# An LSTM step on one core: one chain for both halves of the hidden state, the cell by a scan, gates in the order f, g and i, o

**Profiler page.** The page is one execution under the profiler, slowest core; times in us unless marked ns, Lnnn a source line. Parts: engine busy times, 40 slices in busy tenths (PEclk is TensorE's granted clock), DMA queues, the critical chain, the costliest instruction groups (busy, mean ns, idle before and its releaser), DMA issues.

```text
span 2141.1 us, 106551 instructions
## 1 busy us (share of the span) xinstructions
PE 1776.9 (83%) x38880; PEld 1643.3 (77%) x38880; DVE 1751.4 (82%) x14735; ACT 892.4 (42%) x6147; POOL 5.7 (0%) x8
## 2 busy tenths in 40 slices
PE   7888888888888888888888888888888888888875
PEld 7777777777777777777777777777777777777774
DVE  6888888888888888888888888888888888888887
ACT  3444444444444444444444444444444444444444
POOL 1000000000000000000000000000000000000000
DMA  2000000000000000000000000000000000000000
GB/s 80 0 0 0 0 0 0 0 0 0 0 0 0 0 0 0 0 0 0 0 20 0 0 0 0 0 0 0 0 0 10 0 0 0 0 0 0 0 9 4
DMA packets 1717, 6.58 MB, mean 3 GB/s; under 512 B 416, under 2 KB 672, under 8 KB 1568
## 3 DMA queue, kind: packets, MB, share of 16 engines
q1 hardware_dynamic: 1696, 6.30, 0.8%
HBM read 4.20 MB, written 2.10 MB: 3 GB/s over the span
## 4 chain that ended last, share of the span: by engine, by line
PE 57%; DVE 38%; issue 4%; DMA 0%; POOLq 0%; POOL 0%; SPq 0%; ACT 0%; DVEq 0%
PE gate_ps L180 30%; PE gate_ps L186 21%; DVE chain_ps L386 13%; DVE prods L380 9%; DVE chain_ps L373 8%; PE xw_ps L192 6%; DVE h_parts L397 5%; DVE acts L391 3%; PE gate_ps L174 1%; PE gate_ps L172 0%; DMA wh_sb<-w_h 0%; POOLq L48 0%; DVE w_max L297 0%; POOL w_top L154 0%; SPq L134 0%
## 5 line engine op out<-in xcount | busy, mean ns | idle before, releaser
L180 PE MATMUL gate_ps<-h_parts,w_lo 128*128 128x2 f16 x16368 | 795.3, 168 | 349.6 <-DVE h_parts L397 349.6
L180 PEld LDWEIGHTS gate_ps<-h_parts,w_lo 128*128 128x128 f16 x16368 | 650.5, 106 | 463.6 <-DVE h_parts L397 460.9
L267 ACT ACTIVATE acts<-chain_ps 128x8 f32<-128x8 f32 x2048 | 363.4, 177 | 1153.8 <-DVE chain_ps L373 1062.4
L186 PE MATMUL gate_ps<-h_parts,w_hi 128*128 128x4 f16 x16368 | 633.6, 166 | 0.0
L373 DVE TENSOR_REDUCE chain_ps<-gate_ps 128x8 f32<-128x16 f32 x2048 | 373.2, 182 | 297.8 <-PE gate_ps L186 201.6
L192 PE MATMUL xw_ps<-x_sb,wx_sb 128*128 (+1 forms) x2016 | 594.8, 402 | 6.9 <-DVE wx_sb L293 6.9
L186 PEld LDWEIGHTS gate_ps<-h_parts,w_hi 128*128 128x128 f16 x16368 | 570.2, 104 | 0.0
L192 PEld LDWEIGHTS xw_ps<-x_sb,wx_sb 128*128 128x128 f32 x2016 | 511.5, 322 | 9.7 <-DVE wx_sb L293 6.9
L273 ACT ACTIVATE o_gate<-acts 128x2 f32<-128x2 f32 x2048 | 400.0, 195 | 0.0
L386 DVE SCALAR_TENSOR_TENSOR chain_ps<-prods 128x2 f32<-128x2 f32 x2048 | 346.2, 169 | 35.2
L397 DVE TENSOR_TENSOR h_parts<-o_gate,chain_ps 128x2 f16<-128x2 f32 x2048 | 320.2, 156 | 45.8
(11 more groups left out here) (31 smaller groups left out, 109.4 us busy)
## 6 DMA issues: line engine op xcount, KB each, us to landing
x_sb<-x_p SPq DMA_DIRECT2D x1, 1984.0 KB, 10.8
wx_sb<-w_x SPq DMA_DIRECT2D x1, 1024.0 KB, 5.2
wh_sb<-w_h SPq DMA_DIRECT2D x1, 1024.0 KB, 6.9
out_p<-out_sb SPq DMA_DIRECT2D x1, 1020.0 KB, 3.9
out_p<-out_sb SPq DMA_DIRECT2D x1, 512.0 KB, 2.7
out_p<-out_sb SPq DMA_DIRECT2D x1, 448.0 KB, 2.5
out_p<-out_sb SPq DMA_DIRECT2D x1, 68.0 KB, 1.6
x_sb<-x_p SPq DMA_DIRECT2D x1, 64.0 KB, 4.9
```

The costliest lines, as they stand in the source:

```text
L180: pe.matmul(step_ps(p, m)[:, g, 0, :], w_tile(w_lo, m, g, k), h, start=False, stop=False, skip_group_check=True)
L186: mm = pe.matmul(step_ps(p, m)[:, g, 0:2], w_tile(w_hi, m, g, k), h, start=False, stop=(k == M - 1), skip_group_check=True)
L267: act.activation(acts[:, p, m, 0:4, :], sums[m], ACT.Tanh, scale=unscale_reg)\
```

**Starting point.**

| what | value |
|---|---|
| median of 3 runs | 2143.8 us (2143.21 to 2143.99) |
| the profiled execution | span 2141.1 us, first to last instruction (its own time is not recorded; the timed runs beside it took 2143.21 to 2143.99 us) |
| the profiled execution's granted TensorE clock | 1.000 |
| PE busy | 1776.9 us (83%), 38,880 matmuls |
| DVE busy | 1751.4 us (82%), 14,735 instructions |
| ScalarE (ACT) busy | 892.4 us (42%), 6,147 instructions |
| chain that ended last | PE 57%, DVE 38%, issue 4% |
| mean of one: L386 new cell, L397 high part of h, L391 kept cell | 169, 156, 154 ns |
| mean of one: L278 tanh of the cell, L273 opening of o | 157, 195 ns |
| L192 input product in one step, two of them / one alone | 0.62 / 0.40 us |

**Computes.**

```python
# x: (2, 1024, 256), h0: (2, 256), Wx and Wh: (256, 1024), b: (1024,), all float32
xW = jnp.einsum('ntd,dg->ntg', x, Wx) + b
c0 = jnp.zeros_like(h0)
def step(carry, xw_t):
    prev_h, prev_c = carry
    a = xw_t + prev_h @ Wh
    i = jax.nn.sigmoid(a[:, :Hdim])
    f = jax.nn.sigmoid(a[:, Hdim:2 * Hdim])
    o = jax.nn.sigmoid(a[:, 2 * Hdim:3 * Hdim])
    g = jnp.tanh(a[:, 3 * Hdim:])
    next_c = f * prev_c + i * g
    next_h = o * jnp.tanh(next_c)
    return ((next_h, next_c), next_h)
_, hs = jax.lax.scan(step, (h0, c0), jnp.swapaxes(xW, 0, 1))
return x + jnp.swapaxes(hs, 0, 1)
```

**Change tried.** Both halves go through every DVE and ScalarE instruction together, with one semaphore where there were two. The gates are sorted into three PSUM banks, f, g with i, and o, which PE finishes in this order, and each has a tanh of its own. Only f keeps two columns of sums, added on DVE; for g, i and o the high weights are loaded once for the high part of h and once for the low part, both summed in PSUM. The new cell comes from one scan over three elements for each of the four lanes: g (kept in two places), i and the carried cell. The opening of o goes from ScalarE to DVE. PSUM and h's parts are no longer doubled, so PE waits for the readers before it puts the next input in. The widening of the input product moves from u = 14 to u = 0 of the next group, and a fifth cut copies the parts of g to a second place.

```diff
-GATES = [2, 0, 1, 3]
-O, I, F, G = range(4)
+GATES = [2, 1, 3, 0]
+O, F, G, I = range(4)
+G_AGAIN = 4
+SLOTS = 5
...
-        xw_sb = sb("xw_sb", [P, R, C, U, X_PARTS, B], BF16)
+        xw_sb = sb("xw_sb", [P, R, M, SLOTS, U, X_PARTS, B], BF16)
...
-        h_parts = sb("h_parts", [P, 2, M, 2, B], F16)
+        h_parts = sb("h_parts", [P, M, 2, B], F16)
         h_ring = sb("h_ring", [P, U, M, B])
-        acts = sb("acts", [P, 2, M, 5, B])
-        o_gate = sb("o_gate", [P, 2, M, B])
-        prods = sb("prods", [P, 2, M, 2, B])
+        tanh_f = sb("tanh_f", [P, N])
+        tanh_o = sb("tanh_o", [P, M, B])
+        o_gate = sb("o_gate", [P, M, B])
+        c_half = sb("c_half", [P, N])
+        scan_in = sb("scan_in", [P, N, 3, 2])
         out_sb = sb("out_sb", [P, LAG + T, M, B])
...
-        gate_ps = [[bank(f"gate_ps{p}{m}") for m in range(M)] for p in range(2)]
-        chain_ps = [bank(f"chain_ps{m}") for m in range(M)]
+        f_bank = bank("f_ps")
+        gi_bank = bank("gi_ps")
+        o_bank = bank("o_ps")
+        f_sum_bank = bank("f_sum_ps")
+        c_bank = bank("c_ps")
+        tanh_c_bank = bank("tanh_c_ps")
         xw_ps = bank("xw_ps")
-        sums = [chain_ps[m][:, 0:4 * B] for m in range(M)]
-        cell = [chain_ps[m][:, 16:16 + B] for m in range(M)]
-        tanh_c = [chain_ps[m][:, 32:32 + B] for m in range(M)]
+        f_ps = f_bank[:, 0:M * 2 * B].rearrange("p (m j s b) -> p m j s b", m=M, j=1, s=2)
+        gi_ps = gi_bank[:, 0:M * 3 * B].rearrange("p (m j b) -> p m j b", m=M, j=3)
+        o_ps = o_bank[:, 0:M * B].rearrange("p (m j b) -> p m j b", m=M, j=1)
+        f_sum = f_sum_bank[:, 0:N]
+        scan_out = c_bank[:, 0:N * 3]
+        cell = c_bank[:, 2:N * 3:3]
+        tanh_c = tanh_c_bank[:, 0:N]
+        scan_flat = scan_in[:].rearrange("p n e s -> p (n e s)")
+        scan_by = scan_flat[:, 0::2]
+        scan_plus = scan_flat[:, 1::2]
+        scan_gig = scan_in[:].rearrange("p n e s -> p n (e s)")[:, :, 1:4]
+        scan_carry = scan_flat[:, 5::6]
...
-        def step_ps(p, m):
-            return gate_ps[p][m][:, 0:4 * 2 * B].rearrange("p (g s b) -> p g s b", g=4, s=2)
+        def gate_ps(m, g):
+            if g == O:
+                return o_ps[:, m]
+            if g == I:
+                return gi_ps[:, m, 1:2]
+            return gi_ps[:, m, 0:3:2]
         @block.tensor
         def _(pe):
...
+            def put_f(r, u, start):
+                of = xw_sb[:, r, :, F:F + 1, u]
+                pe.matmul(f_ps.rearrange("p m j s b -> p m j (s b)"), ident[:],
+                          of[:, :, :, 0:2].rearrange("p m j s b -> p m j (s b)"),
+                          start=start, stop=False, skip_group_check=True)
+                return pe.matmul(f_ps[:, :, :, 0], ident[:], of[:, :, :, 2], start=False, stop=not start,
+                                 skip_group_check=True)
+            def put_parts(ps, slots, r, u, start):
+                for part in range(X_PARTS):
+                    mm = pe.matmul(ps, ident[:], xw_sb[:, r, :, slots, u, part], start=(start and part == 0),
+                                   stop=(not start and part == X_PARTS - 1), skip_group_check=True)
+                return mm
+            def put_gi(r, u, start):
+                return put_parts(gi_ps, slice(G, G_AGAIN + 1), r, u, start)
+            def put_o(r, u, start):
+                return put_parts(o_ps, slice(O, O + 1), r, u, start)
+            def low_f():
+                for k in range(M):
+                    for m in range(M):
+                        pe.matmul(f_ps[:, m, 0, 0], w_tile(w_lo, m, F, k), h_parts[:, k, 0],
+                                  start=False, stop=False, skip_group_check=True)
+            def high_f():
+                for k in range(M):
+                    for m in range(M):
+                        mm = pe.matmul(f_ps[:, m, 0].rearrange("p s b -> p (s b)"), w_tile(w_hi, m, F, k),
+                                       h_parts[:, k].rearrange("p s b -> p (s b)"),
+                                       start=False, stop=(k == M - 1), skip_group_check=True)
+                return mm
+            def weights(w, part, g):
+                for k in range(M):
+                    for m in range(M):
+                        out = gate_ps(m, g)
+                        mm = pe.matmul(out, w_tile(w, m, g, k), h_parts[:, k, part:part + 1].to_broadcast(out.shape),
+                                       start=False, stop=(part == 1 and k == M - 1), skip_group_check=True)
                 return mm
             def input_product(chunk, k, ts, n):
@@ -194,34 +239,36 @@
             def step(r, u, inputs):
-                p = (u + 1) % 2
+                t = r * U + u
+                r_next, u_next = r + (u + 1) // U, (u + 1) % U
                 if u == U - 1:
                     pe.wait_ge(xw_cut, r + 2)
-                for m in range(M):
-                    put_inputs(p, m, r + (u + 1) // U, (u + 1) % U, True)
+                pe.wait_ge(f_sum_done, t + 1)
+                put_f(r_next, u_next, True)
                 if inputs:
                     if u == 0:
                         pe.wait_ge(xw_whole_done, r + AHEAD)
-                    for i in range(C * KD):
-                        if 1 + i * (U - 2) // (C * KD) == u:
-                            mm = input_product(i // KD, i % KD, bass.ds((r + AHEAD) * U + LAG, U), U)
-                            if i == C * KD - 1:
-                                mm.then_inc(xw_done, 1)
-                pe.wait_ge(h_hi_done[0], r * U + u + 1)
-                low_weights(p, 0, 0)
-                low_weights(p, 0, 1)
-                pe.wait_ge(h_hi_done[1], r * U + u + 1)
-                low_weights(p, 1, 0)
-                low_weights(p, 1, 1, range(2))
-                pe.wait_ge(h_lo_done[0], r * U + u + 1)
-                high_weights(p, 0, 0)
-                pe.wait_ge(h_lo_done[1], r * U + u + 1)
-                high_weights(p, 1, 0).then_inc(gates_done[0], 1)
-                high_weights(p, 0, 1)
-                low_weights(p, 1, 1, range(2, 4))
-                high_weights(p, 1, 1).then_inc(gates_done[1], 1)
+                    mm = input_product(u // KD, u % KD, bass.ds((r + AHEAD) * U + LAG, U), U)
+                    if u == U - 1:
+                        mm.then_inc(xw_done, 1)
+                pe.wait_ge(tanh_gi_done, t + 1)
+                put_gi(r_next, u_next, True)
+                pe.wait_ge(tanh_o_done, t + 1)
+                put_o(r_next, u_next, True)
+                pe.wait_ge(h_hi_done, t + 1)
+                low_f()
+                weights(w_lo, 0, G)
+                weights(w_lo, 0, I)
+                pe.wait_ge(h_lo_done, t + 1)
+                high_f().then_inc(f_done, 1)
+                for g in (G, I):
+                    for part in range(2):
+                        mm = weights(w_hi, part, g)
+                mm.then_inc(gi_done, 1)
+                weights(w_lo, 0, O)
+                weights(w_hi, 0, O)
+                weights(w_hi, 1, O).then_inc(o_done, 1)
...
+            def gate_tanhs(t):
+                act.wait_ge(f_sum_done, t + 1)
+                act.activation(tanh_f[:], f_sum, ACT.Tanh, scale=unscale_reg).then_inc(tanh_f_done, 1)
+                act.wait_ge(gi_done, t + 1)
+                act.activation(scan_gig.rearrange("p (m b) e -> p m b e", b=B),
+                               gi_ps.rearrange("p m j b -> p m b j"), ACT.Tanh, scale=unscale_reg)\
+                   .then_inc(tanh_gi_done, 1)
+                act.wait_ge(o_done, t + 1)
+                act.activation(tanh_o[:], o_ps[:, :, 0], ACT.Tanh, scale=unscale_reg).then_inc(tanh_o_done, 1)
+            def cell_tanh(t):
+                act.wait_ge(c_done, t + 1)
+                act.activation(tanh_c, cell, ACT.Tanh, scale=0.5).then_inc(tanh_c_done, 1)
+            act.wait_ge(cleared, 6)
             with act.Fori(0, R) as r:
                 for u in range(U):
-                    p, t = u % 2, r * U + u
-                    gates(p, 0, t)
-                    gates(p, 1, t)
-                    out_gate(p, 0, t)
-                    cell_tanh(p, 0, t)
-                    out_gate(p, 1, t)
-                    cell_tanh(p, 1, t)
+                    gate_tanhs(r * U + u)
+                    cell_tanh(r * U + u)
...
+            dve.memset(scan_in[:, :, 2, 0], 1.0).then_inc(cleared, 1)
...
-                dve.tensor_tensor(input_part(r, 2), left, input_part(r, 1), ALU.subtract).then_inc(xw_cut, 1)
-            CUTS = [cut_part0, cut_left, cut_part1, cut_part2]
+                dve.tensor_tensor(input_part(r, 2), left, input_part(r, 1), ALU.subtract).then_inc(xw_part2_done, 1)
+            def g_again(r):
+                dve.wait_ge(xw_part2_done, r + 1)
+                again, g = (xw_sb[:, r, :, s].rearrange("p m u s b -> p m (u s b)") for s in (G_AGAIN, G))
+                dve.tensor_copy(again, g).then_inc(xw_cut, 1)
```

(157 more changed lines are left out.)

**Estimate beforehand.** The prediction took one recurrent step's dependency chain, not an engine's busy share, as the bound: 2144 - 82 (shorter steps) + 70 (widening at group starts) = 2132 us, given as 2130, range 2085 to 2175.

**After the run.** New time over old: 1.2023, so slower.

The changed kernel takes 2577.45 us (median of 4, 2574.79 to 2580.18) where the kernel before takes 2143.86: a ratio of 1.2023 (95% interval 1.2007 to 1.204). It is 20% slower; the forecast was 2130 us and faster.

A forecast was written before the change was run, and what follows sets the result against it.

The forecast's parts named there:

- 82 won in the steps: Recurrent loop: each step about 0.08 us shorter, 2.07 to 1.99 us, over 1,023 steps.
- 70 lost to the widening of the input product: Start of 61 groups: PE about 1.15 us late, behind widening (0.48), product (0.22) and six identity matmuls.
- 0.15 us of hand-overs: o's path at a step's end: all hand-overs together, within the 0.64 us added after o's matmuls at 1.37.
- the 44th matmul ends last: Step's end: o's last matmul, ready at 1.37 us, sets the end; the cell's path ends some 0.1 us earlier.
- 0.02 us that I had taken off on a guess: Step sum 2.01 taken as 1.99 us, since a PE-to-ScalarE hand-over may cost no more than one to DVE.
- a dearer path of o: o's hand-overs cost 0.04 us more per step: step 2.03, kernel about 2170 us; slower by over 0.2% given 0.32.

**Why the prediction was wrong.**

**The main cause: PE's loop got too long and its code was loaded again at every turn.** The forecast was 2144 - 82 + 70 us: 82 won in the steps, 70 lost to the widening of the input product, and nothing for the loop itself. The change raised the loop's body from 1,216 to 1,728 recorded matmuls and weight loads; the forecast priced those instructions by their rate in a step and never asked whether the loop's code still stays with the engine. In the changed kernel the step in which PE's loop turns takes 8.71 us in the mean instead of 2.10, with 4.59 and 1.49 us of idle time in which PE waits for nothing that the profile shows, and the instruction queue moves 630 packets instead of 14. 61 turns x 6.62 us = 404 of the 434 us that the kernel lost; the other 30 come from the steps (2.10 against 2.067 us). The proof is in two pairs of kernels whose engines do the same work. With the old kernel's loop body merely doubled, that kernel went from 2142.93 to 2290.56 us and from 14 to 379 packets. With the new kernel's body cut to half by an inner loop it took 2307.85 us and 17 packets, and with that inner loop written out again 2572.65 us and 630 packets (both of these take the first half's input weights twice).

The Trainium skill, page "Runtime: NRT & Kernel Launch", section "Instruction fetch mechanics", says that instructions come in blocks of 16 KiB, and that a taken branch to code outside the current window of two blocks has to fetch it before execution goes on. The trace agrees with the block, since 10.32 MB in 630 packets are 16.4 KB each, and with the place, since the wait stands at the loop's first matmul. What fills the wait is not shown: at the turn of 1022 us one packet moves as the body's last matmuls end (about 1021.9), one at about 1023.0, and none in the 3.5 us before PE starts again at 1026.59. Nor is a window of two blocks, 256 instructions each by the same section, what this loop shows: a body of 1,216 recorded instructions ran without reloading. The 2,048 instructions that the section gives for PE's store as a whole lie above the 1,216 and the 1,728 as recorded, and no run here tests that figure. Where the limit lies between 1,216 and 1,728 was not measured (waits and register instructions, which the records leave out, come on top), nor why a turn cost about 5 us with bodies of 32 steps and 6.6 with 16.

**The step (forecast 1.99 us, a gain of 82 us; measured 2.08 in most steps and 2.10 in the mean, a loss of 30).** The forecast added the 44 matmuls, the tanh of o, its opening, the high part of h and 0.15 us of hand-overs. That the 44th matmul ends last, with o, was right: its tanh starts 1.39 us after the step's first weight load (the matmul itself was forecast at 1.37), the scan takes 0.19 us (0.19 forecast), and the cell's tanh is done 0.05 us before the opened o. The hand-overs were mis-sized: behind the tanh of o alone they took 0.19 us, and 0.11 of it lay between the opening of o and the high part of h, where the instruction waits for two semaphores. With the waits moved so that each of the two instructions that make h's parts has one, the gap was 0.06 us, some steps took 2.02 us, and the kernel 2531.0 us. The opening of o took 0.17 and not 0.15 us, and 0.02 us that I had taken off on a guess were not there.

**The widening of the input product (forecast 1.15 us in each of 61 groups, 70 us).** PE does wait for it at the group's start, but in the changed kernel as timed this hides behind the wait for code, and the 404 us contain it. Where the loop does not turn it shows: with a loop body of 32 steps the 31 starts of a group without a turn take 3.79 us in the mean, 1.70 more than other steps. The widening itself takes 0.48 us as forecast; but the product starts 0.17 us after its end, and from there to the step's first recurrent matmul 0.84 us pass, where I had priced the product at 0.22 us and then only six matmuls with the identity. So even without the reloading the kernel would be slower: 2144 + 30 + 61 x 1.70 = about 2278 us, by an estimate from these rows.

**The way in which I could be wrong.** I named a dearer path of o, 0.04 us a step and 2170 us. The step came out dearer still, about 0.1 us above the forecast, but that is the smaller part (112 of the 447 us by which the forecast missed). The large one was not on the list at all.

**What to carry to other kernels.**

When a change adds instructions to an unrolled loop, count the body of the loop for each engine, weight loads included, beside the time of its instructions; in the profile, look at the packets of the instruction queue and for idle time put down to issue at the loop's first line. A wait that appears once in a loop's turn is told from a wait of the work by changing only how many steps a turn holds: both lengths run the same instructions. And an operation moved to where its reader is already waiting costs its hand-overs as well as its own time.

**What the runs showed of the hardware that I had not expected.**

- PE ran a loop of 1,216 recorded instructions 62 times with 14 packets on the instruction queue in the whole run, and one of 1,728 with 630 packets, about 10 (some 160 KB) for each turn. In the group after the turn at 1022 us they come some 4 to 5 us apart through all 16 steps, and not only at the turn. Doubling the body to 2,432 in the old kernel gave 379 packets with 30 turns.
- A turn with reloading costs PE two waits, not one: 4.59 us in the mean at the first matmul of the body, and 1.49 us some 30 recorded instructions later. With bodies of 32 steps the first was 3.2 to 3.3 us.
- A turn of a loop whose code is at hand was not free: with the inner loop of 8 steps the step after its turn took 2.56 us in the mean, where the same step took 2.00 with that loop written out. How much of it is the branch and how much the setting of addresses behind it was not separated.
- A DVE instruction with two semaphore waits started 0.09 to 0.11 us after the last of them (scan, high part, low part of h); with one wait, the two parts of h started 0.04 to 0.06 us after it.
